# Inverse roots of three tiles made on 112x8 values that transfers bring together and spread again

### Which function is being tuned?

```python
h = tok(x, ...)                       # image tokens
h = concatenate([h, txt], axis=1)     # 3264 tokens of 64 channels, 8 batches
h = h + attn(layernorm(h), Wq, Wk, Wv, Wo)
h = h + ffn(layernorm(h), ...)        # only the top half of the tokens by router weight

def layernorm(x, eps=1e-05):
    m = mean(x, axis=-1); v = var(x, axis=-1)
    return (x - m) / sqrt(v + eps)

# attn: 8 query heads, 4 key heads of 8 channels, rotary, causal softmax
scores = einsum('bhqd,bhkd->bhqk', q, k) / sqrt(8) + causal
out = einsum('bhqk,bhkd->bhqd', softmax(scores), v) @ Wo.T
# ffn: weights = x @ wr + br; the 1631 tokens of the largest weights are
# run through gelu(x @ w1 + b1) @ w2 + b2, scaled by their weight, added to x
```

### What was edited?

For each of the first three tiles the variance of one partition per strip is stored to DRAM (2x448 values), loaded as 112x8, and the root is made there by the same ten operations. The result is stored to DRAM, and loaded by two transfers that repeat it over the 64 channels of each strip. VectorE's list of calls is put in another order: the root of a tile comes after the residual of the next tile and ahead of that tile's copy and square, and the product with the centred tile comes later still. The tile is normalised in the same buffer as before.

```diff
--- before.py
+++ after.py
@@ -943,12 +943,20 @@
         self.eps = sbuf("variance_eps", [P, 1])
         self.eps_set = sem("variance_eps_set")
         self.powered = sem("inverse_root_steps")
+        self.compact = sbuf("compact_variances", [ROWS, CTILES - 1, HALVES, RUN])
+        self.root = sbuf("compact_roots", [ROWS, CTILES - 1, HALVES, RUN])
+        self.product = sbuf("compact_products", [ROWS, HALVES, RUN])
+        self.variances_stored = [sem(f"tile{m}_variances_stored") for m in range(CTILES - 1)]
+        self.compact_loaded = [sem(f"tile{m}_variances_compact") for m in range(CTILES - 1)]
+        self.rooted = sem("compact_roots_ready")
+        self.roots_stored = [sem(f"tile{m}_roots_stored") for m in range(CTILES - 1)]
+        self.roots_spread = [sem(f"tile{m}_roots_spread") for m in range(CTILES - 1)]
         self.normed_ready = sem("first_normed_ready")
         self.total_ready = sem("total_ready")
 
 
 def attention(nc, split, maxima, normed, q_rows, k_rows, v_keys, masks_sb, heads_out, attn, sums, heads_loaded, attn_ready,
-              o_stored, pads_set, consts, h0, h2, centred, deviation, square, out_sb, last):
+              o_stored, pads_set, consts, h0, h2, centred, deviation, square, out_sb, last, roots):
 
     def const(name):
         a, b = CONST_AT[name]
@@ -1090,6 +1098,9 @@
                       [(n, (CTILES - 2, v, first)) for n, (v, first) in enumerate(((0, 0), (0, 3), (1, 0), (1, 3)), 1)]
                       + [(LOW_AT + 1, None)]
                       + [(LOW_AT + 2 * n, (CTILES - 1, v, first)) for n, (v, first) in enumerate(((0, 0), (0, 3), (1, 0), (1, 3)), 1)]]
+        for k, (stage, m) in side_at.items():
+            if stage == 2:
+                transfers += [(began[k + 1], 4, m), (began[k + 2], 7, m), (began[k + 4], 5, m), (began[k + 5], 6, m)]
         transfers.sort(key=lambda transfer: transfer[0:2])
 
         with nc.Block(no_gpsimd_drain=True) as block:
@@ -1131,6 +1142,23 @@
                             load_heads(sp, CTILES - 1, 0, slice(0, GH), 0, CT, heads_out, attn, sums, heads_loaded)
                             load_heads(sp, CTILES - 1, 0, slice(GH, NH), 0, LAST_FROM, heads_out, attn, sums, heads_loaded)
                             load_heads(sp, CTILES - 1, 1, slice(0, GH), 0, TXT, heads_out, attn, sums, heads_loaded)
+                    elif kind == 4:
+
+                        sp.wait_ge(var_copied, u + 1)
+                        sp.dma_start(roots[u], deviation[0:P:C, u]).then_inc(last.variances_stored[u], 16)
+                    elif kind == 7:
+
+                        sp.wait_ge(last.variances_stored[u], 16)
+                        sp.dma_start(last.compact[:, u], roots[u].rearrange("e (p j) -> p e j", j=RUN)).then_inc(last.compact_loaded[u], 16)
+                    elif kind == 5:
+
+                        sp.wait_ge(last.rooted, u + 1)
+                        sp.dma_start(roots[u].rearrange("e (p j) -> p e j", j=RUN), last.root[:, u]).then_inc(last.roots_stored[u], 16)
+                    elif kind == 6:
+
+                        sp.wait_ge(last.roots_stored[u], 16)
+                        for e in range(HALVES):
+                            sp.dma_start(deviation[C * e:C * (e + 1), u], roots[u, e:e + 1].to_broadcast([C, CT])).then_inc(last.roots_spread[u], 16)
                     else:
                         store(u)
                 for u in range(NU - 2, NU):
@@ -1176,16 +1204,21 @@
                     dve.wait_ge(var_ready, m + 1)
                     nc.vector.tensor_scalar(deviation[:, m], side_ps, EPS, None, ALU.add).then_inc(var_copied, 1)
 
-                def normalise_tile(m):
-
-                    v, y, product = deviation[:, m], sums[:, m], attn[:, m]
-                    dve.wait_ge(var_copied, m + 1)
+                def invert_root(m):
+
+                    v, y, product = last.compact[:, m], last.root[:, m], last.product[:]
+                    dve.wait_ge(last.compact_loaded[m], 16)
                     root_step(nc.vector.tensor_scalar(y.bitcast(I32), v.bitcast(I32), -0.5, float(ROOT_SEED), ALU.mult, ALU.add))
                     for _ in range(ROOT_ITERATIONS):
                         root_step(nc.vector.tensor_tensor(product, y, y, ALU.mult))
                         root_step(nc.vector.scalar_tensor_tensor(out=product, in0=product, scalar=-0.5, in1=v, op0=ALU.mult, op1=ALU.mult))
                         root_step(nc.vector.scalar_tensor_tensor(out=y, in0=product, scalar=1.5, in1=y, op0=ALU.add, op1=ALU.mult))
-                    nc.vector.tensor_tensor(v, centred[:, m], y, ALU.mult).then_inc(last.normed_ready, 1)
+                    nc.vector.sem_inc(last.rooted, 1)
+
+                def normalise_tile(m):
+
+                    dve.wait_ge(last.roots_spread[m], 16 * HALVES)
+                    nc.vector.tensor_tensor(deviation[:, m], centred[:, m], deviation[:, m], ALU.mult).then_inc(last.normed_ready, 1)
 
                 assert CTILES == 4
                 normalise_heads(0)
@@ -1194,15 +1227,18 @@
                 square_centred(0)
                 normalise_heads(2)
                 copy_variance(0)
-                normalise_tile(0)
                 residual(1)
+                invert_root(0)
                 square_centred(1)
                 normalise_heads(3)
+                normalise_tile(0)
                 copy_variance(1)
+                residual(2)
+                invert_root(1)
+                square_centred(2)
                 normalise_tile(1)
-                residual(2)
-                square_centred(2)
                 copy_variance(2)
+                invert_root(2)
                 normalise_tile(2)
 
             @block.gpsimd
@@ -1916,6 +1952,7 @@
     q_parts = scratch("q_parts_dram", (PARTS, NH * HD, S), BF16)
     k_parts = scratch("k_parts_dram", (PARTS, KV * HD, S), BF16)
     heads = scratch("heads_dram", (NH, HD + 1, S))
+    roots = scratch("inverse_roots_dram", (CTILES - 1, HALVES, CT))
     with ExitStack() as ctx:
         consts = ctx.enter_context(nc.sbuf_tensor("consts", [P, CONSTS], F32))
         h0 = ctx.enter_context(nc.sbuf_tensor("h0", [P, SL], F32))
@@ -1942,7 +1979,7 @@
             tokens(nc, a["x"], a["txt"], a["constants"], consts, h0, split, maxima, q_rows, k_rows, v_keys, masks_sb,
                    image_then_tokens[:].rearrange("p (n x) -> p n x", x=X_TILE), normed_then_heads, rotated_then_sums)
             attention(nc, split, maxima, normed_then_heads, q_rows, k_rows, v_keys, masks_sb, heads, attn, sums, heads_loaded, attn_ready,
-                      o_stored, pads_set, consts, h0, h2, centred, deviation, square, out_sb, last)
+                      o_stored, pads_set, consts, h0, h2, centred, deviation, square, out_sb, last, roots)
         finish(nc, max_scores, last, out_sb[:, LAST_RING], attn, attn_ready, h0, h2, centred, deviation, square, consts, a["select_table"], out)
```

### What did one profiled run look like?

How to read it: one execution, slowest core, us unless ns; L and a number is a source line. 1 busy time by engine, 2 the same in 40 slices (tenths; PEclk the granted TensorE clock), 3 DMA queues, 4 the chain that set the end, 5 groups by cost and what they waited for, 6 DMA issues and landing times. The chain is left out here.

```text
span 638.1 us, 13116 instructions; the slowest of 8 cores (635.3 to 638.1 us)
## 1 busy us (share of the span) xinstructions
PE 572.5 (90%) x5253; PEld 195.6 (31%) x5253; DVE 520.2 (82%) x629; ACT 452.4 (71%) x935; POOL 94.0 (15%) x172
## 2 busy tenths in 40 slices
PE   4999986687988999999999999999999998998986
PEld 1233422232333223323233233223333332222443
DVE  0355657999789999999999999999999999871456
ACT  1355253354577778878888889899988988998346
POOL 9003223212322010202001010011001002002000
PEclk9999987577899899999999999999999999999779
DMA  8900434310011000000000000000001100000001
GB/s 252 331 4 1 80 62 56 75 31 6 2 26 34 17 6 2 7 1 7 2 2 6 2 2 6 3 2 7 3 1 35 60 2 2 16 2 1 0 1 53
DMA packets 11517, 19.21 MB, mean 30 GB/s; under 512 B 2732, under 2 KB 9432, under 8 KB 11328
## 3 DMA queue, kind: packets, MB, share of 16 engines
q1 hardware_dynamic: 11024, 17.65, 10.8%
q10 hardware_dynamic: 432, 0.72, 0.5%
HBM read 14.67 MB, written 3.59 MB: 29 GB/s over the span
## 5 line engine op out<-in xcount | busy, mean ns | idle before, releaser
L1322 ACT ACTIVATE probs<-scores 128x512 f32<-128x512 f32 (+5 forms) x733 | 352.4, 546 | 90.9 <-PE scores L1371 82.0
L449 DVE TENSOR_REDUCE part_max<-max_scores 128x2 f32<-128x1024 f32 (+3 forms) x378 | 393.0, 1106 | 20.8 <-PE max_scores L376 12.8
L1401 PE MATMUL out_acc<-probs,v_keys 128*32 128x256 f32 (+4 forms) x2704 | 218.8, 396 | 3.7 <-ACT probs L1322 1.3
L376 PE MATMUL max_scores<-k_rows,q_rows 64*128 64x512 bf16 (+5 forms) x784 | 147.4, 377 | 26.8 <-DVE part_max L449 24.7
L1371 PE MATMUL scores<-q_rows,k_rows 64*128 64x512 bf16 (+5 forms) x733 | 148.6, 360 | 4.3 <-ACT probs L1322 3.3
L1401 PEld LDWEIGHTS out_acc<-probs,v_keys 128*32 128x32 f32 (+1 forms) x2704 | 53.8, 108 | 96.4 <-issue 59.1
L1371 PEld LDWEIGHTS scores<-q_rows,k_rows 64*128 64x128 bf16 (+1 forms) x733 | 48.7, 95 | 96.2 <-ACT probs L1322 81.4
L376 PEld LDWEIGHTS max_scores<-k_rows,q_rows 64*128 64x128 bf16 (+1 forms) x784 | 37.7, 95 | 117.6 <-DVE part_max L449 79.3
L1264 POOL TENSOR_SCALAR_AFFINE_SELECT probs<-probs 128x256 f32<-128x256 f32 (+1 forms) x104 | 41.7, 405 | 135.2 <-ACT probs L1322 134.7
L878 DVE TENSOR_TENSOR gated<-gate,image_then_tokens 128x448 f32<-128x448 f32 x36 | 24.0, 710 | 33.7 <-ACT gate L828 29.8
L828 ACT ACTIVATE gate<-max_scores,consts 128x448 f32<-128x448 f32 x36 | 21.1, 632 | 28.8 <-PE max_scores L746 22.6
(11 more groups left out here) (200 smaller groups left out, 368.3 us busy)
## 6 DMA issues: line engine op xcount, KB each, us to landing
image_then_tokens<-in_x SPq DMA_DIRECT2D x4, 754.0 KB, 14.5
image_then_tokens<-in_x SPq DMA_DIRECT2D x4, 580.0 KB, 13.1
q_rows<-q_parts_dram SPq DMA_DIRECT2D x36, 56.0 KB
consts<-in_constants SPq DMA_DIRECT2D x1, 1792.0 KB, 21.3
q_parts_dram<-q_st SPq DMA_DIRECT2D x7, 168.0 KB, 2.8
k_rows<-k_parts_dram SPq DMA_DIRECT2D x36, 28.0 KB
heads_dram<-image_then_tokens SPq DMA_DIRECT2D x40, 18.0 KB
rotated_then_sums<-heads_dram SPq DMA_DIRECT2D x6, 112.0 KB
```

Source lines behind the costliest of these rows:

```text
L376: last = nc.tensor.matmul(x.max_scores[to:to + m, n % M_RING, v, 0:keys], x.q_rows[half(v), g, p, q0:q0 + m], x.k_rows[half(v), g, k0:k0 + ...
L449: nc.vector.tensor_reduce(x.part_max[0:m, u % 2, i, :, p, c], x.max_scores[0:m, n % M_RING, :, 0:keys], AX_X, ALU.max).then_inc(x.max_used, 1)
L1322: nc.scalar.activation(probs[0:keys, k % P_RING, s, o:width[t]], banks[bank_of[n]][0:keys, o:width[t]], ACT.Exp, scale=float(HD) ** -0.5). ...
L1401: last = nc.tensor.matmul(out_acc[VW * s:VW * s + VW, lo:hi], v_keys[0:keys, g, j, v], probs[0:keys, k % P_RING, s, lo:hi], start=(j == 0 ...
```

### What were the times without the change?

| | |
|---|---|
| median of 3 runs | 639.97 us (639.83 to 640.48) |
| profiled execution | 639.92 us, span of its slowest core 638.1 us |
| busy in the span | TensorE 572.5, VectorE 520.2, ScalarE 452.4, GpSimd 94.0 us |
| busy, 570 to 575 us | TensorE 4.85, VectorE 4.72, ScalarE 5.00 us |
| one VectorE pass over 128x448 (copy, square, root operation) | 0.62 us |
| ScalarE, one exponential on 128x448 | 0.54 us |
| TensorE's granted clock, 535 to 585 us | 1.00 |

### What happened to the run time?

New time over old: 1.0055, so slower.

| | before | changed |
|---|---|---|
| median of 4 runs | 640.11 us (639.83 to 640.48) | 643.55 us (642.96 to 643.80) |
| ratio, 95% interval | | 1.0055 [1.0043, 1.0067], 3.4 us slower |
| profiled execution | 639.92 us | 643.72 us |
| span of its slowest core | 638.1 us (core 4) | 641.9 us (core 1) |
| spans of all cores | 635.3 to 638.1 us | 634.3 to 641.9 us |

VectorE lost 13.6 us of work and the kernel became slower. They answer to those of before.

What follows compares the result with a forecast made beforehand. The prediction took TensorE's fixed order in the last 50 us of attention as the bound, stopped only by late VectorE results. Sum: +3.2 + 0.4 - 1.3 = +2.3 us, so 642.3 us, 8 in 10 between 640.4 and 645.5.

Steps and rivals of the forecast that it cites:

- The removed waits: End of attention: TensorE's waits of 0.68 and 0.65 us for the next tile's residual go; gain at most 1.3 us.
- The second term: The rest of VectorE's saved work is off the path, as VectorE is idle 13.36 us before the last stage.
- The moment of arrival: The first tile's values, after two transfers of 1.7 to 2.3 us each, are there at 551.7 to 552.8 us.
- The price of the new wait: TensorE's wait for the second tile's square in late attention: some 3 us, put into the sum as +3.2.
- The second tile's transfers: They start behind the new wait and may cost 0 to 1 us more; +0.4 us in the sum.
- The third tile's chain: Its four transfers should still end just inside the 13 us of slack before the last stage.

### Why was the prediction right?

The forecast was 642.3 us, slower by 2.3; measured were 643.55 us, slower by 3.4, inside the range of 640.4 to 645.5. The direction and the mechanism held: one new wait outweighs two old ones. That the total came so close is in part luck: the new wait cost about twice what the forecast gave it, and a shorter last stage, which it had not foreseen, took some of that back. Point by point:

- **Main cause.** TensorE waits 2.3 to 3.9 us, core by core, for the square of the second tile. VectorE had to make the first tile's root first, and its values arrived at 552.89 us on the slowest core, since SyncE issued their store only behind six loads of heads, at 548.45. With that store and load issued ahead of the loads, everything else equal, the kernel took 637.55 us instead of 643.55; with the root put behind the square in VectorE's order and the transfers left late, 638.28 us.
- **The removed waits: right.** The forecast gave 0.68 + 0.65 us for the two centring products. Both waits are gone. With the store and load issued ahead of the loads of heads, the stretch from the first side product to the last stage took 56.43 us on core 4 (532.45 to 588.88) against 57.88 before (531.50 to 589.38), 1.45 us less. The new order alone, with the wide roots kept, removed the two waits but brought others of 0.78 and 2.65 us for the squares (643.55 us), so the gain needs the short roots too. The second term, that all other work saved on VectorE is off the path, held too: 13.6 us less of its work bought no more than this in that stretch.
- **The moment of arrival: close.** Forecast 551.7 to 552.8, measured 552.89 on core 1, just above; root done near 554.5, measured 554.87; square done near 555.8, measured 556.3. The forecast gave each of the two transfers 1.7 to 2.3 us. The store took 1.7; the load took 2.75 on core 1, but 1.6 to 1.8 us on the seven others.
- **The price of the new wait: too small.** The forecast saw a wait of some 3 us, put 3.2 into its sum (its own times give 3.1), and took it at its own length. On core 1 the same stretch took 62.77 us (531.26 to 594.03), 6.34 more than the 56.43 without any such wait, for a wait of 3.92. On core 2 it took 60.01 us (531.06 to 591.07), 3.58 more for a wait of 2.41. Over the eight cores 1.2 to 2.4 us came on top of the wait. Yet the two old waits, 1.33 us together, had made the stretch only 1.45 us longer. The difference is TensorE's clock: it stayed at 1.00 around the old waits, and behind the new one it went to 0.50 on every core, for some 3 us on seven cores (1.2 to 1.7 us on top) and nearly 7 us on core 1 (2.4 on top). No run here takes the low clock away from the wait, so this share of the cost is read from the rows and not shown by an experiment.
- **The slowest core counts.** One forecast wait for all cores stood for eight that differ by 1.6 us. The metric took the worst, core 1, whose load of the variances was 1 us slower than elsewhere and which then ran longest at half clock.
- **The second tile's transfers: too dear.** The forecast gave them 0.4 us. No later side product waited for VectorE, on any core.
- **The third tile's chain: right.** The forecast had its transfers end inside VectorE's idle time before the last stage. The last operation ended at 587.85 us with 6.2 us to spare on core 1.
- **Not foreseen: a shorter last stage.** From its first product to the end of the span it took 47.9 us on core 1 (594.03 to 641.9) against 48.7 on core 4 before (589.38 to 638.1). For the slowest cores the sum closes: 4.89 in attention, -0.85 in the last stage, -0.24 in an earlier start of the side products, 3.80 us, which is 641.9 - 638.1.

The small roots pay a nearly fixed price for each operation, 0.17 us on 112x8 against 0.62 on 128x448, not one fifty-sixth. The Trainium skill gives for an fp32 operation on two tensors (N+151)/0.96 ns (VectorE: DVE Perf Modes, section on the TRN2 errata), N being the elements of a partition; the trace agrees, with 0.167 us for N = 8 and 0.625 for N = 448 as means.

### What carries over to other kernels?

When an engine's work is replaced by a trip through DRAM, look up where the issuing queue stands at that moment, and what the waiting engine has queued behind the result; either one moved was worth 5 to 6 us here. An engine with 13 us of idle time at the end can still be the one that is late in the middle: check each product that another engine takes in a fixed order, every tile of it, since the room between two such products differs from tile to tile. Look at the clock behind a wait before you price it: two waits of 0.7 us cost little more than their length here, while waits of 2.3 us and more were followed by half clock on every core and cost 1.2 to 2.4 us on top. And price the wait on the slowest of the cores.

### What did the runs show of the hardware that was not expected?

- TensorE's granted clock went from 1.00 to 0.50 (1.2 GHz) behind the new wait on all eight cores, though the wait was only 2.3 to 2.9 us on seven of them. On core 2 and core 6 (2.41 us) the product right behind it still took 1.02 us, and the fall came after it. The waits of 0.68 and 0.65 us in the kernel before left the clock at 1.00. With eight extra score products put ahead of the wait, the clock fell on six cores although TensorE then idled only 0.99 to 2.42 us, and held on two that idled 0.82 and 0.94, until their next waits of 2.59 and 1.80 us. So the length of the last wait alone doesn't decide. The Trainium skill says that the throttled clock is the default and that activity releases it (TensorE: Matmul & The Clock Gate, Part 1); the trace agrees in that the clock came back to 1.00 on every core once TensorE was at work again, on core 1 past 562 us.
- Before, all eight cores ran at half clock for some 3 us within the first 5 us of the last stage (granted 0.66 in them on core 4). After the change seven of eight had full clock there, and all eight with the values fetched early. With these the stage was 46.9 us long on core 4 against 48.7. The program of that stage is the same in all three; what sets the clock there stays open.
- Tiny transfers cost time, not bytes: 3.5 KB to DRAM took 1.6 to 1.7 us from issue to the next issue that waited for it, and the load as 112x8 took 1.6 to 1.8 us to the root that waited for it on seven cores and 2.75 on one.
